# A two-layer graph kernel: the three node stages rebuilt around columns in component order

### What is the reference?

```python
h = relu(layernorm(x))                        # node stage 1
q, k, v = (h @ W.T + b for W, b in ...)       # 8 heads of 32
sim = (q[dst] * k[src]).sum(per head) * scale # attention over edges
p = exp(sim - segment_max(sim, dst)[dst])
agg = segment_sum(p / segment_sum(p, dst)[dst] * v[src], dst)
x = x + agg @ Wo.T + bo                       # node stage 2
h = relu(layernorm(x))
x0, x1 = h[:, :64], h[:, 64:].reshape(n, 64, 3)
s0, y0 = x0 @ sc_w0 * a, x0 @ lin1_w0 * a     # a is one number for each node
s1, y1 = (einsum('nuc,uv->nvc', x1, w) * a for w in (sc_w1, lin1_w1))
w = silu(edge_scalars @ fc_w1) @ fc_w2        # convolution over edges
mids = products of w, y0[src], y1[src] and edge_attr
z0a, z0b, z1a, z1b = split(segment_sum(mids, dst))   # node stage 3
o0 = z0a @ lin2_w00 + z0b @ lin2_w01
o1 = einsum(z1a, lin2_w10) + einsum(z1b, lin2_w11)
x = x + sin(pi/8) * s + cos(pi/8) * o * a
```

### Which lines change?

The host orders the 256 columns by component (64 scalars, then the 64 first, second and third components), so that the convolution's node weights become blocks of 128 by 128. The two norms are worked out in pieces (six before attention, ten of five tiles between), beside the projections; the node loops are unrolled. In the stage between, the second pass runs nine tiles behind the first in one loop. The attention sum becomes two groups of 128 rows, and the denominators get an array of their own (8 rows), which the stage between transposes, inverts for five tiles at once, widens on ScalarE and transposes back. The small tables of edge positions are worked out on GpSimd instead of VectorE. The convolution's sum has four groups instead of five, so that the last stage feeds TensorE from it without a copy on ScalarE.

```diff
+    PIECES = [(0, 2), (2, 10), (10, 20), (20, 30), (30, 40), (40, 50)]   # nodes_before_attention
...
+            rows(0)
+            sp.dma_start(w_sb[:, :, :], a["wqkv"]).then_inc(s_w, 16)
+            sp.dma_start(b_sb[:, :], a["bqkv"].to_broadcast([P, WID])).then_inc(s_w, 16)
+            rows(1)
+            tables.load(sp)
...
+        @block.gpsimd
+        def _(gp):
+            tables.work_out(gp)
+            places.work_out(gp, TILES)
...
+            for j in range(NT):
+                take(j)
...
+                for _ in range(2):
+                    if j >= 3 and nxt < NT and rooted is None:
+                        stats(nxt)
...
             def sums(b, x):                                 # attention_batches, VectorE
-                v.tensor_tensor(acc[0:ROWS, :, bass.ds(n0, W)], acc[0:ROWS, :, bass.ds(n0, W)], turned,
-                                ALU.add).then_inc(S.sum, 1)
+                v.tensor_tensor(acc[:, :, bass.ds(n0, W)], acc[:, :, bass.ds(n0, W)], turned, ALU.add).then_inc(S.sum, 1)
+                v.tensor_tensor(den[:, bass.ds(n0, W)], den[:, bass.ds(n0, W)], turned_den, ALU.add).then_inc(S.sum, 1)
...
+    LAG = 9                                                 # nodes_between
+    PIECES = [(q, q + 5) for q in range(0, NT, 5)]
...
+            for k in range(NT + LAG):                       # VectorE
+                if k % 5 == 0 and k + 5 < NT:
+                    invert(k // 5 + 1)
+                if k + 1 < NT:
+                    normalise(k + 1)
+                if k < NT:
+                    add(k)
+                if 0 <= k - 1 < NT:
+                    stats(k - 1)
+                    if (k - 1) % 5 == 4:
+                        L.variance(v, (k - 1) // 5)
+                if 0 <= k - LAG < NT:
+                    take(k - LAG)
+                if 0 <= k - 6 < NT and (k - 6) % 5 == 0:
+                    L.factors(v, (k - 6) // 5)
...
+            def project(j):                                 # TensorE
+                pe.wait_ge(s_copied, j + 1)
+                if j >= 2:
+                    pe.wait_ge(s_skip, j - 1)
+                    pe.wait_ge(s_y, j - 1)
+                both = ps_m[j % 2][:, :].rearrange("p (k f) -> p k f", k=2)
+                for c in range(2):
+                    mm = pe.matmul(both[:, :, c * P:(c + 1) * P], hT[:, j % 2, c, :],
+                                   w_sb[:, c, :].rearrange("p (k f) -> p k f", k=2), start=True, stop=True)
+                mm.then_inc(s_prod, 1)
...
+            for k in range(NT + LAG):
+                if k % 5 == 0 and k + 5 < NT:
+                    turn_den(k // 5 + 1)
+                if k + 2 < NT:
+                    spread(k + 2)
+                if 0 <= k - LAG + 1 < NT:
+                    turn(k - LAG + 1)
+                if k + 1 < NT:
+                    out(k + 1)
+                if 0 <= k - LAG < NT:
+                    project(k - LAG)
...
-                    v.tensor_tensor(acc[MUL:P, 2:5, nodes], acc[MUL:P, 2:5, nodes],    # convolution, VectorE
-                                    ps[MUL:P, W:4 * W].rearrange("p (k w) -> p k w", w=W), ALU.add).then_inc(S.sum, 1)
+                    v.tensor_tensor(acc[MUL:P, 2:4, nodes], acc[MUL:P, 2:4, nodes],
+                                    ps[MUL:P, W:3 * W].rearrange("p (k w) -> p k w", w=W), ALU.add).then_inc(S.sum, 1)
+                    v.tensor_tensor(acc[0:MUL, 3, nodes], acc[0:MUL, 3, nodes], ps[MUL:P, 3 * W:4 * W],
+                                    ALU.add).then_inc(S.sum, 1)
...
-                    for k in range(OUT):                    # nodes_after, TensorE
-                        mm = pe.matmul(ps[s][:, 0:EMBED], own[:, s, k, :], w_sb[:, k, :], start=k == 0, stop=k == OUT - 1)
+            for j in range(NT):
+                if j >= 4:
+                    pe.wait_ge(s_fin, j - 3)
+                for k in (0, 2, 1, 3):
+                    half = slice(k % 2 * P, (k % 2 + 1) * P)
+                    mm = pe.matmul(ps[j % 4][:, half], acc[:, k, j * P:(j + 1) * P], w_sb[:, k, :], start=k < 2,
+                                   stop=k >= 2, skip_group_check=True)
+                mm.then_inc(s_prod, 1)
```

More of the change, by code:

```diff
@@ L274, in __init__ @@
[L274 to L280, removed]
@@ L297, in scalar @@
[L297 to L324, removed]
@@ L326, in tensor @@
[L326 to L353, removed]
+        self.stat, self.step, self.var, self.root, self.norm = (sem(n) for n in ("stat", "step", "var", "root", "norm"))
@@ new lines, in deviation, with factors @@
+    def deviation(self, act, p):
+        a, z = self.pieces[p]
+        act.wait_ge(self.var, p + 1)
+        act.activation(self.scale[:, a:z], self.scale[:, a:z], ACT.Sqrt).then_inc(self.root, 1)
+    def factors(self, v, p):
+        a, z = self.pieces[p]
+        v.wait_ge(self.root, p + 1)
+        self._next(v, v.reciprocal(self.scale[:, a:z], self.scale[:, a:z]))
+        v.scalar_tensor_tensor(out=self.shift[:, a:z], in0=self.shift[:, a:z], scalar=-1.0, in1=self.scale[:, a:z],
+                               op0=ALU.mult, op1=ALU.mult).then_inc(self.norm, 1)
@@ L369, in nodes_before_attention @@
         o_sb = sb("o_sb", [P, 2, WID])
[L370 to L375, removed]
+        h = sb("h", [P, 2, EMBED])
+        hT = sb("hT", [P, 2, 2, P])
+        ps_t = [ctx.enter_context(nc.psum_tensor(f"pre_turned{i}", [P, 2, P], F32)) for i in range(2)]
@@ new lines, in nodes_before_attention @@
+        ps_m = [ctx.enter_context(nc.psum_tensor(f"pre_prod{i}", [P, 1024], F32)) for i in range(2)]
+        L = LayerNorm(nc, ctx, "pre", PIECES)
+        s_w, s_scaled, s_relu, s_turned, s_copied, s_prod, s_taken = (
+            sem("p_" + n) for n in ("w", "scaled", "relu", "turned", "copied", "prod", "taken"))
+        places = WindowPlaces(nc, ctx, a, K, "pre", sem("p_places_in"), sem("p_places"))
+        s_x = [sem(f"p_x{q}") for q in range(len(PIECES))]
+        s_stored = [sem(f"p_stored{i}") for i in range(2)]
@@ new lines, in _ @@
+            rows(0)
[3 more added lines that the diff above has]
+            tables.load(sp)
+            rows(2)
+            places.load(sp)
+            for q in range(3, len(PIECES)):
+                rows(q)
+            for j in range(NT):
+                if j == 8:
+                    tables.store(sp)
+                sp.wait_ge(s_taken, j + 1)
+                row = slice(j * P, (j + 1) * P)
+                sp.dma_start(kv_table[row, :], o_sb[:, j % 2, 0:2 * EMBED]).then_inc(s_stored[j % 2], 16)
+                sp.dma_start(q_table[row, :], o_sb[:, j % 2, 2 * EMBED:WID]).then_inc(s_stored[j % 2], 16)
@@ L411, in _ @@
-            step(v.tensor_scalar(b_sb[:, 2 * EMBED:WID], b_sb[:, 2 * EMBED:WID], HDIM ** -0.5, None, ALU.mult))
-            v.sem_inc(s_scaled, 1)
-            for q in range(PIECES):
-                v.wait_ge(s_x[q], 16)
-                with v.Fori(q * n, (q + 1) * n) as i:
-                    N.row_stats(v, i)
-            N.statistics(v, step)
-            def both(i):
-                for s in range(2):
-                    v.wait_ge(N.s_prod[s], i + 1)
-                    v.wait_ge(s_stored[s], 32 * i)
-                    v.tensor_tensor(o_sb[:, s, :], N.ps_m[s][:, 0:WID], b_sb[:, :],
-                                    ALU.add).then_inc(N.s_taken[s], 1)
@@ L425, in _, with stats, take @@
-            rounds(v, h, both)
+            def stats(j):
+                if j == L.pieces[L.piece(j)][0]:
+                    v.wait_ge(s_x[L.piece(j)], 16)
+                L.row(v, j, x_sb[:, j, :])
+            def take(j):
+                v.wait_ge(s_prod, j + 1)
+                if j >= 2:
+                    v.wait_ge(s_stored[j % 2], 32 * (j // 2))
+                v.tensor_tensor(o_sb[:, j % 2, :], ps_m[j % 2][:, 0:WID], b_sb[:, :], ALU.add).then_inc(s_taken, 1)
+            for j in range(2):
+                stats(j)
@@ new lines, in _ @@
+            L.variance(v, 0)
+            L.factors(v, 0)
+            v.wait_ge(s_w, 32)
+            v.tensor_scalar(w_sb[:, :, 2 * EMBED:WID], w_sb[:, :, 2 * EMBED:WID], HDIM ** -0.5, None,
+                            ALU.mult).then_inc(s_scaled, 1)
+            v.tensor_scalar(b_sb[:, 2 * EMBED:WID], b_sb[:, 2 * EMBED:WID], HDIM ** -0.5, None,
+                            ALU.mult).then_inc(s_scaled, 1)
+            for j in range(2, 10):
+                stats(j)
+            L.variance(v, 1)
@@ L431, in _, with turn @@
+            L.deviation(act, 0)
+            relu(0)
+            relu(1)
+            copy(0)
+            L.deviation(act, 1)
+            for j in range(2, NT):
+                relu(j)
+                copy(j - 1)
+                for p in range(2, len(PIECES)):
+                    if j - 1 == 8 + 5 * (p - 2):
+                        L.deviation(act, p)
+            copy(NT - 1)
         @block.tensor
         def _(pe):
-            pe.wait_ge(s_scaled, 1)
-            N.tensor(pe)
+            def turn(j):
```

(175 more changed lines are left out.)

447 lines of the change are left out of this document (180 added, 267 removed).

### Where does the old version spend its time?

How to read it: one execution, slowest core, us unless ns; L and a number is a source line. 1 busy time by engine, 2 the same in 40 slices (tenths; PEclk the granted TensorE clock), 3 DMA queues, 4 the chain that set the end, 5 groups by cost and what they waited for, 6 DMA issues and landing times. The chain is left out here.

```text
span 2683.0 us, 54144 instructions
## 1 busy us (share of the span) xinstructions
PE 2379.7 (89%) x13136; PEld 1935.3 (72%) x13136; DVE 2163.3 (81%) x3985; ACT 1356.6 (51%) x4106; POOL 1612.6 (60%) x1673
## 2 busy tenths in 40 slices
PE   2987888888888888888799599999999999999989
PEld 1655566566566566565674399999999999999978
DVE  5338888888888888887684489999999999999952
ACT  1335555555555555554004555555555555555546
POOL 0007777777777777774400277777777777777720
PEclk9997999999999999999899799999999999999989
DMA  5338888888888888884403333333333333333352
GB/s 173 141 131 252 252 254 250 250 252 250 250 252 251 247 253 252 246 251 141 127 0 124 128 109 109 108 109 108 109 109 107 109 109 108 109 106 109 108 162 76
DMA packets 241530, 441.86 MB, mean 165 GB/s; under 512 B 77684, under 2 KB 140284, under 8 KB 241343
## 3 DMA queue, kind: packets, MB, share of 16 engines
q0 software_dynamic: 106496, 327.26, 40.0%
q1 hardware_dynamic: 134975, 113.95, 14.0%
HBM read 401.08 MB, written 39.96 MB: 164 GB/s over the span
## 5 line engine op out<-in xcount | busy, mean ns | idle before, releaser
L1550 POOL DMA_INDIRECT y_c<-y_table,idx_c x832 | 793.8, 954 | 456.5 <-issue 243.1
L914 POOL DMA_INDIRECT kv_b<-kv_table,idx_b x832 | 790.8, 950 | 453.2 <-issue 249.8
L1702 PEld LDWEIGHTS ps_c_c<-sel_c,msg_c 128*128 128x128 f32 x3328 | 453.1, 192 | 0.0
L1702 PE MATMUL ps_c_c<-sel_c,msg_c 128*128 128x38 f32 x3328 | 444.4, 259 | 0.0
L1169 PE MATMUL ps_q_b<-qw_b,selT_b 128*128 128x256 f32 x1664 | 411.9, 391 | 21.9 <-ACT selT_b L1096 21.9
L1699 PE MATMUL ps_c_c<-sel_c,msg_c 128*128 128x152 f32 x1664 | 404.0, 325 | 1.0 <-DVE msg_c L1592 1.0
L1183 PE MATMUL ps_p_b<-kv_b,sel_b 128*80 128x264 f32 x1664 | 403.0, 391 | 0.0
L1687 PE MATMUL ps_w_c<-fc_c,hid_c 128*128 128x256 f32 x1664 | 396.2, 381 | 0.0
L1640 ACT ACTIVATE sel_c<-iota,dst_rel 128x38 f32<-128x38 f32 x832 | 203.4, 316 | 333.6 <-PE ps_c_c L1702 333.6
L1169 PEld LDWEIGHTS ps_q_b<-qw_b,selT_b 128*128 128x128 f32 x1664 | 313.1, 193 | 73.2 <-issue 23.0
L1687 PEld LDWEIGHTS ps_w_c<-fc_c,hid_c 128*128 128x128 f32 x1664 | 318.3, 191 | 43.9
(11 more groups left out here) (133 smaller groups left out, 2927.0 us busy)
## 6 DMA issues: line engine op xcount, KB each, us to landing
rows_b<-dst_rows SPq DMA_DIRECT2D x104, 256.0 KB, 4.1
kv_b<-kv_table,idx_b POOLq DMA_INDIRECT x832, 3.8
qw_b<-q_table SPq DMA_DIRECT2D x104, 128.0 KB, 4.9
y_c<-y_table,idx_c POOLq DMA_INDIRECT x832
x_sb<-in_x SPq DMA_DIRECT2D x10, 1280.0 KB, 13.5
kv_table<-o_sb SPq DMA_DIRECT2D x50, 256.0 KB, 2.0
q_table<-o_sb SPq DMA_DIRECT2D x50, 128.0 KB, 1.9
y_table<-y_sb SPq DMA_DIRECT2D x50, 128.0 KB, 1.7
```

The source lines that it names most:

```text
L914: gp.indirect_dma_start(kv[:, r, t, :], None, kv_table, bass.IndirectOffsetOnAxis(ap=idx[:, r, t:t + 1].bitcast(U32), axis=0)).then_inc(S. ...
L1550: gp.indirect_dma_start(y[:, m, t, :], None, y_table, bass.IndirectOffsetOnAxis(ap=idx[:, q, k * TS + t:k * TS + t + 1].bitcast(U32), axis ...
L1702: mm = pe.matmul(out[:, (4 + m) * W:(5 + m) * W], msg[:, u, t, m * P:(m + 1) * P], at[:, 0, :], start=False, stop=t == t1 - 1, skip_group_ ...
```

### How fast was the old version?

| what | before |
| --- | --- |
| median time of the runs | 2681.51 us |
| profiled execution: time / span | 2685.08 us / 2683.0 us |
| nodes before attention | first projection at about 50 us, last result at 193 us |
| attention over edges | first gather at 199.3 us, last sum at 1271.7 us |
| nodes between | first addition at 1296.9 us, last store issued at 1509.7 us |
| convolution over edges | first gather at 1521.2 us, last sum at 2583.8 us |
| nodes after | first product at 2590.7 us, end at 2683.0 us |
| busy: PE / DVE / ACT / POOL | 89% / 81% / 51% / 60% |

### Did it help?

Change in run time: -3.5%.

The changed kernel takes 2590.02 us (median of 4 runs, 2584.62 to 2592.95), the kernel before, beside it on the same chip, 2683.24 us (2681.07 to 2685.05): a ratio of 0.9651, 95% interval 0.9631 to 0.967. The profiled execution took 2588.21 us, its span is 2586.4 us.

The account below looks back on a forecast made before the run. The prediction took gathers to pace the edge loops (no change), and TensorE or its chain with VectorE the node stages. Savings of 31, 40 and 35 us sum to 106 us, giving 2575 us, range 2530 to 2612 us.

Parts of the forecast that it names:

- The edge loops: Attention and convolution edge stages: paced by gathers of 1.25 us, extra VectorE adds fit into its waiting, 0 us change.
- The last stage: After the convolution: TensorE is full, narrow products take 1.1 us a tile, 55 us for 49 tiles, 35 us less.
- The stage between: Between the layers: merged loop of 41 tiles at 3.5 us plus some 30 us, 174 us in all, 40 us less.
- the ring: Merged loop between the layers: normalise, two TensorE products, then y and skip follow in a chain, 3.5 us a tile.
- the feared way to a slower kernel: VectorE paces both edge loops (60 us), TensorE gets half its clock between layers (80 us): 2715 us; slower: chance 0.02.
- the two ends: Start and finish of the merged loop between the layers, counted at some 30 us beside its 41 steps.
- The stage ahead of the attention: Before attention: TensorE starts near 18 us instead of about 50 and keeps its pace, 31 us less.

### Why was the prediction nearly right, step by step?

The prediction was 2575 us; 2590 us was measured. The change made the kernel 93 us faster, and all of it lies in the three node stages, which are 98.1 us shorter in the traces, while the edge loops are 1.5 us longer: 45 us behind the convolution, where the products of TensorE are half as wide, 35 us between the layers and 18 us ahead of the attention. The largest part, the last one, is shown to come from the width: with ScalarE's copies put back and the narrow products kept, the stage took 56.3 us, against 54.1 without copies and 99.2 with wide products.

*The edge loops were said to cost nothing, being paced by the gathers.* That held: +3.8 and -2.3 us in about 1070 each. With one more small addition beside every sum they grew by 4.0 and 1.3 us. The price is in the slack: in 900 us of the attention GpSimd now waits 13.4 us for TensorE to free a buffer (1.8 before), and VectorE idles 25.8 us ahead of its first work on gathered rows (36.5 before); of the 19.4 us of VectorE's work that the further addition put into those 900 us, most was still taken up by waiting.

*The last stage was to give 35 us, since TensorE is full there and the products are half as wide; it gave 45.* The mechanism was right, the price of one tile was mis-sized. Eight half-products of 128 columns were put at 1.1 us, from a timeline row in which six took 0.83 us. In an unbroken stream the tile takes 0.893 us, so a half-product follows the one before it by 0.112 us, while its own record is 0.275 us long. The row of six is therefore five such steps and one whole record, 5 x 0.112 + 0.275 = 0.83 us, and scaling it by 8/6 counted a part of that record again in every tile: 49 tiles take 44 us where 55 were reckoned.

*The stage between was to give 40 us, from a ring of 3.5 us a tile; it gave 35.* The ring is a chain that leads back to itself in every step of the merged loop: VectorE normalises a tile, TensorE multiplies it by wo and only then projects an earlier tile, VectorE takes up that projection and only then normalises the next tile. The ring is there: a plain step takes 3.29 us, 1.42 us of it VectorE waiting for the projection, and with the two TensorE products of a step exchanged, and nothing else, that stage took 183.7 us instead of 214.4 and the kernel 2557.63 us instead of 2590.02. Nor did the ring cost TensorE its clock, as the feared way to a slower kernel had it: the granted clock was 1.00 from 1330 to 1430 us.

From the first addition to the last store 174 us were reckoned, 41 steps of 3.5 us and 30 us at the two ends; it took 184 us, 41 steps of 3.36 us on average, which is 138 us, and 46 us at the ends. The term that was mis-sized is the ends, which lacked a stall at the stage's beginning. While GpSimd adds bo to x, seven VectorE instructions on five numbers a partition take 15.9 us instead of 1.4, and TensorE stands idle with them (15.54 us), after which the products with wo of the next two tiles take 2.07 and 1.91 us instead of 1.03, at a granted clock of 0.50. With that addition left out the seven took 1.4 us and the stage 20.4 us less (4.4 us of it because the first addition to x no longer waits for GpSimd). The trace of before did not show such small instructions beside GpSimd's work; the norm in pieces is what put them there. That the stage still gave 35 us is in part luck: its first addition came 19.4 us after the attention's last sum instead of 25.2, which the sum had not counted.

In its order as changed, the merged loop is worth nothing over two passes: with the second pass put wholly behind the first the kernel took 2583.78 us. So the forecast had the length of the loop nearly right, but it is not the merging that made the stage shorter than before. The passes themselves became shorter: put one after the other they take 99 us, the stall included, and 79 us, against some 111 and 102 in the kernel before. VectorE's inverting of the denominators fell from 50 instructions of 0.92 us to 10 of 0.41 us, and the projection, which had kept TensorE busy throughout the second pass (40.00 us of the 40 from 1440 to 1480), has half its columns. How much each of the two is worth no run shows.

*The stage ahead of the attention was to give 31 us: TensorE starts at 18 us instead of 50 and keeps its pace; it gave 18.* It started at 15.0 us. The second half of the step failed: 50 tiles at the steady 2.80 us are 140 us (143.3 in the kernel before), and it took 159.9. One stop of 4.63 us came from a result whose buffer was still being stored, the store issued behind loads of x in the same queue, and the tile behind it took 5.46 us instead of 2.75, at a granted clock of 0.50; a wait of 2.19 us for the next norm factors gave another tile of 4.54 us. Together that is about 4.6 + 2.7 + 2.2 + 1.8 = 11.3 us of the 19.9 lost; the rest is spread over the first tile (4.40 us, 4.11 before), three later norm boundaries of about 1.2 us and smaller losses. With the last three loads of x issued behind the first stores, the stop was 0.71 us, its tile 2.82 us, and the attention began 6.1 us sooner (2.8 us sooner than the earliest of the other runs).

So the early start gave 13 us less than reckoned, the stage between 5 us less, the last stage 10 us more, and the edge loops took 1.5 us: together the 9.4 us by which the traces' gain fell short of the sum of 106. The total came nearer than its parts, because the misses have different signs.

### What carries over to other kernels?

Where two engines hand work to each other in a merged loop, write down the ring: the step lasts as long as the chain that leads from one instruction back to itself, and exchanging two products in one engine's order can be worth more (32 us here) than the merge. When work is moved to an earlier time, look at what else runs then: here the first results came to share their queue with the loads, and the small norm instructions of VectorE came to stand beside GpSimd's additions, and both cost a part of the gain. Price a stream of short products by the spacing or the busy time of many, not by scaling the row of a few.

### What did the runs show of the hardware?

**Small VectorE instructions beside GpSimd.** With GpSimd adding two SBUF operands in instructions of 5.55 us, a VectorE tensor_tensor or tensor_scalar on 128 x 5 numbers took up to 5.50 us, without that work 0.17 us. Instructions of VectorE with one operand in PSUM, and the norm statistics on 256 numbers, kept their 0.42 us beside the same work. The Trainium skill, in "SBUF — State Buffer", section "Who interferes with whom", says that a VectorE instruction with two SBUF inputs contends with a GpSimd instruction that reads SBUF, that one in a two-port mode, which tensor_scalar can enter, contends with GpSimd, that the first to issue has the shared ports for its whole instruction while the other is blocked, and that a VectorE instruction with at most one SBUF input outside those modes does not contend. The trace agrees on which instructions suffer. On how long it differs: with GpSimd's work in 50 instructions of about 0.7 us, one VectorE instruction waited not for one of them but stood for 22.72 us, until all were done and a conversion behind them; cutting GpSimd's work into short pieces made the stage 10.2 us longer. Why VectorE gets a turn between long instructions and none between short ones the runs do not show.

**A short stop of TensorE costs twice.** After standing for 4.63 us, the next tile's eight products took 5.46 us, and after 2.19 us 4.54 us, where 2.75 us is usual. The granted clock was 0.50 from 33.8 to 39.3 us, in the first of these tiles, which is the lower of the two levels (1.2 GHz), and 0.64 from 53.2 to 57.9 us, in the second, so part of it was at the lower. With the first stop shortened to 0.71 us, the tile took 2.82 us at a granted clock of 1.00; after stops of 1.1 us it took 2.84 us.
